# Second feed-forward layer of the first phase as three products of rounded parts

## The edit

From the second tile on, the second layer of the first phase is three products: high x high, low x high, high x low. ScalarE copies each gelu block into a rounded high part, GpSimd subtracts it in place into the low part (GL0, over PG), and both take the same of MD once, after the first tile (MDL over MD). The high parts live in rows of OA, V, WQ and WK that are free then. Half of the high weights is later overwritten in V, so GpSimd carries it by way of XTH to W2 for the last phase, whose own rounding by VectorE is gone. The first of the four blocks does all sixteen products that need no low gelu part ahead of the eight that do.

```diff
@@ -68,6 +68,7 @@
 
 K_FIRST = {c: min(n for n, (_, a) in enumerate(CH) if a == c) for c in range(NT)}
 FIRST_ROWS = 4
+FIRST_V = NB - 2 * BT
 
 
 MX0 = [[(CH.index((j, c)), qs) for c in range(j, -1, -1) for qs in range(BT) if CH.index((j, c)) < AHEAD]
@@ -102,7 +103,10 @@
 def program(nc, x, w_exp_t, up_w, outer, down_w, w_con, b_con, down_b, wq, wk, wv, wo, out):
     ctx = ExitStack()
     with ctx:
+        AT_BYTE = {}
+
         def sb(name, shape, dt=f32):
+            AT_BYTE[name] = nc.sbuf_base
             return ctx.enter_context(nc.sbuf_tensor(name, shape, dt))
 
         def sem(name):
@@ -181,8 +185,7 @@
             return TURNS[n - 2] if n >= 2 else None
 
         GH, GL = (t[:, :].rearrange("p (b t) -> p b t", b=HB) for t in (KT, QT))
-        MDH = W2[:, :, :, :, :].rearrange("p a w k d -> p (a w k d)")[:, 0:HB * D].rearrange("p (b d) -> p b d", b=HB)
-        MDL = X2[:, :, :, :].rearrange("p a k t -> p (a k t)").rearrange("p (b d) -> p b d", b=HB)
+        KEPT = W2[:, :, :, :, :].rearrange("p a w k d -> p (a w k d)")[:, 0:HB // 2 * D]
 
         CK, CQ, NK, NQ = KT[0:NEXT, :], QT[0:NEXT, :], KT[NEXT:P, :], QT[NEXT:P, :]
 
@@ -194,6 +197,28 @@
 
         COPY = [oa[:, 5 * DK * TILE + i * TILE:5 * DK * TILE + (i + 1) * TILE] for i in range(C_BUFFERS)]
         OT, SUMS, XT2B = [wide(i) for i in range(2)], [wide(2 + i) for i in range(2)], wide(4)
+
+        def rounded_at(name, home, first, n):
+
+            return nc.alloc_sbuf_tensor_at(name, [P, n], f32, offset=AT_BYTE[home] + 4 * first)
+
+        GH0_OA = rounded_at("GH0_OA", "OA", BT * D, (HB - 2) * TILE)
+        GH0_V = rounded_at("GH0_V", "V", FIRST_V * H * DV, 2 * TILE)
+        MDH_V = rounded_at("MDH_V", "V", FIRST_V * H * DV + 2 * TILE, HB // 2 * D)
+        MDH_Q, MDH_K = (rounded_at(f"MDH_{w}", w, 0, DK * D) for w in ("WQ", "WK"))
+        MDL_ALL = rounded_at("MDL", "MD", 0, HB * D)
+        GL0_ALL = rounded_at("GL0", "PG", 0, HB * TILE)
+
+        def pieces(t, w, n):
+            return [t[:, i * w:(i + 1) * w] for i in range(n)]
+
+        GH0, GL0 = pieces(GH0_OA, TILE, HB - 2) + pieces(GH0_V, TILE, 2), pieces(GL0_ALL, TILE, HB)
+        MDH_HOMES = [MDH_Q[:, :], MDH_K[:, :]] + pieces(MDH_V, DK * D, 2)
+        MDH0 = [b for t in MDH_HOMES for b in pieces(t, D, 2)]
+        MDH = MDH0[0:HB // 2] + pieces(KEPT, D, HB // 2)
+        MDL = pieces(MDL_ALL, D, HB)
+        GH2, GL2 = ([t[:, b, :] for b in range(HB)] for t in (GH, GL))
+        XTH_ALL = XTH[:, :, :].rearrange("p k t -> p (k t)")
 
         def fold_scratch(t):
             w, a = t[:, 0:W_LEN], FOLD_A
@@ -249,6 +274,7 @@
         mx_ps, mx_red, m_step, mt_ev = (sem(n) for n in ("mx_ps", "mx_red", "m_step", "mt_ev"))
         os_ev, out_done = sem("os_ev"), sem("out_done")
         mdh_rdy, mdl_rdy, gl_rdy = sem("mdh_rdy"), sem("mdl_rdy"), sem("gl_rdy")
+        gh_rdy, mdh_kept, mdh_back, ones_rdy = (sem(n) for n in ("gh_rdy", "mdh_kept", "mdh_back", "ones_rdy"))
 
 
         passed = [sem(f"passed_{e}") for e in ("pool", "dve", "pe", "sp")]
@@ -603,8 +629,27 @@
                                         OB[:, :].unsqueeze(1).to_broadcast([P, BT, D]), ALU.add).then_inc(xb_rdy, 1)
 
             pool.wait_ge(ob_rdy, 1)
+            def low_second():
+
+                pool.wait_ge(mdh_rdy, len(MDH_HOMES))
+                pool.wait_ge(y_ps, BT + 1)
+                for i, high in enumerate(MDH_HOMES):
+                    nc.gpsimd.tensor_tensor(MDL_ALL[:, i * DK * D:(i + 1) * DK * D].bitcast(f32r),
+                                            MD[:, 2 * i:2 * i + 2, :].rearrange("p a b -> p (a b)"), high, ALU.subtract).then_inc(mdl_rdy, 1)
+
+            def low_gelu(t):
+
+                for b in range(HB):
+                    pool.wait_ge(gh_rdy, (t - 1) * HB + b + 1)
+                    nc.gpsimd.tensor_tensor(GL0[b].bitcast(f32r), G[:, b, :], GH0[b], ALU.subtract).then_inc(gl_rdy, 1)
+
             for t in range(NT):
                 add_bias(t, seq_f(t))
+                if t == 1:
+                    low_second()
+                if t:
+                    low_gelu(t)
+            nc.gpsimd.tensor_copy(XTH_ALL.bitcast(f32r), MDH_V[:, :]).then_inc(mdh_kept, 1)
 
             def copy_v(h, c):
 
@@ -651,7 +696,11 @@
 
             pool.wait_ge(v_ev, NT * BT + FREE_V)
             for c in ORDER:
+                if c == FIRST_V // BT:
+                    pool.wait_ge(ones_rdy, 1)
                 copy_v(0, c)
+            pool.wait_ge(mdh_kept, 1)
+            nc.gpsimd.tensor_copy(KEPT.bitcast(f32r), XTH_ALL).then_inc(mdh_back, 1)
             for g in range(GROUP_N):
                 for u in group_units(g):
                     mask(u)
@@ -705,6 +754,19 @@
                 act.wait_ge(mu_ps, n + 1)
                 nc.scalar.activation(MU[:, i // 2, (i % 2) * 512:(i % 2 + 1) * 512].bitcast(f32r), bank(2 + n), ACT.Copy
                                      ).then_inc(mu_ev, 1)
+            def high_gelu(t, b):
+
+                act.wait_ge(gelu_done, t * HB + b + 1 + FREE_H)
+                nc.scalar.activation(GH0[b].bitcast(f32r), G[:, b, :], ACT.Copy).then_inc(gh_rdy, 1)
+
+            def high_second():
+
+                act.wait_ge(w_low, 3)
+                act.wait_ge(md_ev, 4)
+                for i, high in enumerate(MDH_HOMES):
+                    nc.scalar.activation(high.bitcast(f32r), MD[:, 2 * i:2 * i + 2, :].rearrange("p a b -> p (a b)"),
+                                         ACT.Copy).then_inc(mdh_rdy, 1)
+
             def gelus(n, y, blocks=range(HB)):
 
                 act.wait_ge(y_ps, y * BT + 1)
@@ -715,6 +777,8 @@
                         nc.scalar.activation(GH[:, b, :].bitcast(f32r), src, ACT.Gelu, bias=GB[:, b:b + 1])
                     nc.scalar.activation(G[:, b, :], src, ACT.Gelu, bias=GB[:, b:b + 1]
                                          ).then_inc(gelu_done, 1)
+                    if 0 < n < NT and b:
+                        high_gelu(n, b - 1)
 
 
             nc.scalar.activation(SQRT_FIRST[:, :], ident[:, 0:1], ACT.Gelu)
@@ -751,6 +815,7 @@
             for t in range(NT + 1):
                 if t == NT:
                     nc.scalar.activation(SQRT_FIRST[:, :], ident[:, 0:1], ACT.Sqrt)
+                    act.wait_ge(mdh_kept, 1)
                     take_v(t - 2, range(BT - 1))
                     std(t + 1, slice(0, BT))
                     take_v(t - 2, range(BT - 1, BT))
@@ -771,11 +836,14 @@
                     high_parts(t - 1)
                 if t < NT:
                     gelus(t, t, range(H_AHEAD, HB))
+                    if t:
+                        high_gelu(t, HB - 1)
                 if t == 0:
                     take_md()
                     high_weights()
                     std(1, slice(0, NB - 2 * BT))
                     nc.scalar.activation(SQRT_FIRST[:, :], ident[:, 0:1], ACT.Gelu)
+                    high_second()
                 if t and t != NT - 1:
                     take_v(t - 1)
 
@@ -819,10 +887,10 @@
 
             for k in range(NT - 1):
                 if k:
-                    act.wait_ge(gl_rdy, k * HB)
+                    act.wait_ge(gl_rdy, (NT - 1 + k) * HB)
                 gelus(k + NT, y_f2(k) - 1)
                 std(k + NT + 3, slice(0, BT))
-            act.wait_ge(gl_rdy, (NT - 1) * HB)
+            act.wait_ge(gl_rdy, 2 * (NT - 1) * HB)
             gelus(2 * NT - 1, Y_LAST)
 
 
@@ -1089,9 +1157,11 @@
                             low_projections()
                             dve.wait_ge(at_ps, 2)
                             dve.wait_ge(w_low, 3)
-                            nc.vector.memset(V[:, :, :, DH:DV], 1.0)
+                            nc.vector.memset(V[:, 0:FIRST_V, :, DH:DV], 1.0)
                     if t == 0:
                         residual_stats(t, t)
+            dve.wait_ge(mdh_kept, 1)
+            nc.vector.memset(V[:, FIRST_V:NB, :, DH:DV], 1.0).then_inc(ones_rdy, 1)
             dve.wait_ge(v_ev, NT * BT + FREE_V)
             nc.vector.memset(O_SUM, 0.0).then_inc(att_init, 1)
 
@@ -1130,9 +1200,7 @@
             scaled(0)
             projected(0, Y_W0)
             normalize(XN, tile_at(0), None)
-            nc.vector.tensor_copy(MDH.bitcast(f32r), MD[:, :, :]).then_inc(mdh_rdy, 1)
-            dve.wait_ge(mdh_rdy, 1)
-            nc.vector.tensor_tensor(MDL.bitcast(f32r), MD[:, :, :], MDH, ALU.subtract).then_inc(mdl_rdy, 1)
+            dve.wait_ge(mdh_back, 1)
             take_transposed_parts(NT, seq_f2(0))
             for k in range(NT - 1):
                 t = tile_at(k)
@@ -1235,6 +1303,25 @@
                               start=(k == 0), stop=(k == nk - 1))
                     if k % 4 == 3:
                         for item in beside[k // 4 * 2:k // 4 * 2 + 2]:
+                            maximum0(*item)
+                last.then_inc(y_ps, 1)
+
+            def split_y_block(b, y, high, low, first, rest, n, beside=()):
+
```

(33 more changed lines are left out.)

## What the kernel has to compute

```python
x = x + 0.5 * ffn(layernorm(x))       # first phase
x = x + attention(layernorm(x))       # 16 heads of 16, causal, 4096 positions
x = x + 0.5 * ffn(layernorm(x))       # last phase

def ffn(x):                           # x 4096 x 256
    h = x @ W_exp + b_exp             # 256 -> 1024
    h = butterfly(h, up_weights)      # 10 stages of 2 x 2
    h = gelu(h + up_bias)
    h = butterfly(h, down_weights)
    return h @ W_con + b_con + down_bias   # 1024 -> 256
```

## Baseline

| | before |
|---|---|
| time, median of 3 | 1912.75 us |
| profiled execution | 1913.25 us, span 1911.5 us |
| TensorE busy | 1869.8 us (98%) |
| VectorE busy | 1634.6 us (86%) |
| ScalarE busy | 1416.7 us (74%) |
| GpSimd busy | 562.6 us (29%) |
| chain that ended last, TensorE | 94% |
| the same, TensorE's y_block line | 7% |
| 200 to 250 us: PE, DVE, ACT, POOL busy | 49.57, 29.82, 11.66, 2.40 us |

### Profiler output for the unedited kernel

How to read it: one execution, slowest core, us unless ns; L and a number is a source line. 1 busy time by engine, 2 the same in 40 slices (tenths; PEclk the granted TensorE clock), 3 DMA queues, 4 the chain that set the end, 5 groups by cost and what they waited for, 6 DMA issues and landing times.

```text
span 1911.5 us, 62638 instructions
## 1 busy us (share of the span) xinstructions
PE 1869.8 (98%) x24312; PEld 1310.3 (69%) x24312; DVE 1634.6 (86%) x3631; ACT 1416.7 (74%) x2884; POOL 562.6 (29%) x1056
## 2 busy tenths in 40 slices
PE   4999999899999999999999999999999999999999
PEld 3788888666666666666666666666666666679998
DVE  7756666799999999999999999999999999747662
ACT  5312221589898998989999998999999899875433
POOL 4100100032232333223233322323332232235444
PEclk9999999899999999999999999999999999999999
DMA  7111221212112111211121121111112121101110
GB/s 204 52 54 53 76 82 54 79 42 54 40 51 45 48 46 41 56 40 51 47 47 45 41 55 41 52 47 46 46 41 55 42 52 34 56 26 67 67 45 23
DMA packets 82840, 102.43 MB, mean 54 GB/s; under 512 B 16752, under 2 KB 45168, under 8 KB 82544
## 3 DMA queue, kind: packets, MB, share of 16 engines
q1 hardware_dynamic: 81920, 98.03, 18.3%
q10 hardware_dynamic: 624, 0.40, 0.1%
HBM read 68.46 MB, written 29.36 MB: 51 GB/s over the span
## 4 chain that ended last, share of the span: by engine, by line
PE 94%; DVE 3%; ACT 1%; DMA 1%; POOL 0%; issue 0%; SPq 0%; POOLq 0%; ACTq 0%; DVEq 0%
PE PS L1385 31%; PE PS L1369 30%; PE PS L1254 9%; PE PS L1204 8%; PE PS L1234 7%; PE PS L1433 5%; PE PS L1310 1%; PE PS L1170 1%; PE PS L1228 1%; DVE OA L1008 1%; DMA PG<-w_exp_t 1%; ACT OA L698 0%; POOL QT L667 0%; DVE OA L912 0%; ACT OA L742 0%
## 5 line engine op out<-in xcount | busy, mean ns | idle before, releaser
L788 ACT ACTIVATE PG<-PS 128x512 f32<-128x512 f32 (+3 forms) x2304 | 1135.0, 568 | 113.3 <-PE PS L1369 84.6
L1032 DVE TENSOR_REDUCE MXP<-PS 128x1 f32<-128x512 f32 x1686 | 1041.5, 681 | 23.7 <-PE PS L1254 16.8
L1254 PE MATMUL PS<-KT,QT 48*128 48x512 f32 (+5 forms) x2304 | 782.6, 430 | 2.7 <-DVE MXP L1032 2.2
L1369 PE MATMUL PS<-QT,KT 50*128 50x512 f32 (+3 forms) x2304 | 732.2, 423 | 2.1 <-DMA QT<-MT 1.5
L1385 PE MATMUL PS<-PG,VH 128*17 128x128 f32 x16896 | 652.8, 275 | 0.5 <-POOL PG L623 0.2
L1385 PEld LDWEIGHTS PS<-PG,VH 128*17 128x17 f32 x16896 | 432.8, 97 | 201.9 <-issue 178.2
L1369 PEld LDWEIGHTS PS<-QT,KT 50*128 50x128 f32 x2304 | 359.1, 184 | 271.8 <-ACT PG L788 198.6
L1254 PEld LDWEIGHTS PS<-KT,QT 48*128 48x128 f32 (+1 forms) x2304 | 373.9, 185 | 22.4 <-DVE MXP L1032 8.9
L1028 DVE CUSTOM_DVE_ANT_0 PS<-PS,MASK 128x128 f32<-128x128 f32 (+3 forms) x512 | 242.0, 511 | 38.6 <-PE PS L1254 35.8
L623 POOL TENSOR_SCALAR_AFFINE_SELECT PG<-PG 128x128 f32<-128x128 f32 x512 | 144.2, 292 | 407.4 <-ACT PG L788 396.8
L716 ACT ACTIVATE PG<-PS,GB 128x512 f32<-128x512 f32 x128 | 90.2, 706 | 154.6 <-PE PS L1204 154.6
(11 more groups left out here) (118 smaller groups left out, 1536.6 us busy)
## 6 DMA issues: line engine op xcount, KB each, us to landing
QT<-q_parts SPq DMA_DIRECT2D x256, 64.0 KB
KT<-k_parts SPq DMA_DIRECT2D x256, 64.0 KB
q_parts<-OA SPq DMA_DIRECT2D x16, 512.0 KB, 2.8
k_parts<-OA SPq DMA_DIRECT2D x16, 512.0 KB, 3.7
QT<-q_parts SPq DMA_DIRECT2D x256, 32.0 KB
KT<-k_parts SPq DMA_DIRECT2D x256, 32.0 KB
o_parts<-OS SPq DMA_DIRECT2D x128, 64.0 KB
OA<-o_parts SPq DMA_DIRECT2D x32, 256.0 KB
```

Source lines behind the costliest of these rows:

```text
L788: nc.scalar.activation(PB[u % P_BUFFERS][:, q0:TILE], bank(s_bank(u))[:, q0:TILE], ACT.Exp, scale=1.0 / DH ** 0.5).then_inc(exp_done, 1)
L1032: nc.vector.tensor_reduce(dst, bank(b), AX.X, ALU.max).then_inc(mx_red, 1)
L1254: mm(bank(b, w), q[0:rows, (BT * place(j) + qs) * P:(BT * place(j) + qs + 1) * P].bitcast(f32r), k[0:rows, c * TILE:c * TILE + w].bitcast( ...
L1369: mm(bank(s_bank(u))[:, q0:TILE], kt[0:SM, kb * P:(kb + 1) * P].bitcast(f32r), qt[0:SM, place(j) * TILE + q0:(place(j) + 1) * TILE].bitcas ...
```

## On the chip

The kernel now needs 0.8% more time.

The changed kernel took 1930.06 us, median of five runs (1927.61 to 1931.23), against 1912.75 us before. The ratio is 1.008, with a 95% interval of 1.0068 to 1.0091: it became slower by about 0.8%. The profiled execution has a span of 1929.1 us.

The account below looks back on a forecast made before the run. It took TensorE to bound the first phase: 13.9 us of matmul saving, less 1, 2, 1.7 and 2 us of costs, was stated as 9.2 us net, giving 1903.5 us, range 1897.5 to 1910.

Parts of the forecast that it names:

- The step that failed: First phase: GpSimd needs 11 us a tile for subtractions and has over 30; VectorE can follow, 1 us taken off.
- the strongest way to the other side: GpSimd and VectorE hinder each other in SBUF, low parts late, 2 us a tile, 1914 us; 0.12 within 0.2%, 0.05 slower.
- 13.9 - 1 - 2 - 1.7 - 2: Matmul saving, less VectorE's pace, held value blocks, last tile's copies and subtractions, and weight rounding plus copy back; stated as 9.2 us.
- 11 us for the low parts of the weights: Second tile: the weights' low parts take GpSimd 11 us first, so only this tile is tight.
- The saved matmul time: Second feed-forward layer, seven tiles: 0.372 us in place of 0.434 a product, 0.062 saved on 224 products, 13.9 us.
- the last tile's wait: Last tile, no transposes or value blocks between: ScalarE's copies and GpSimd's last subtractions, 1.38 us each, cost about 1.7 us.
- 2 us for held value blocks: After the last gelu two copies delay the first value eviction, holding the third value block 0.3 us: 2 us over six tiles.
- ScalarE's copies: Eight blocks a tile, near 0.60 us each; beside a 0.69 us gelu that fits TensorE's 1.36 us a block.
- The copy for the last phase: GpSimd's copy back before the first masks costs perhaps 1 us.
- the rounding moved off VectorE: Before the last phase: taking the split off VectorE gains nothing, since it was hidden.

## Afterwards

### Why the prediction was wrong

It forecast 1903.5 us; 1930.06 us was measured.

**The main cause.** GpSimd's new subtractions hold VectorE's operations whose operands all lie in SBUF. These are the small steps of the layer norm's statistics and the normalization, and TensorE's transposes for the Q, K and V projections wait for them. Most operations on four columns took 0.9 to 1.2 us in place of 0.16 while GpSimd subtracted, a normalized block 1.05 us in place of 0.41 on average, and TensorE waited 19.6 us for the normalization where it had waited 1.5 us. Two pairs of runs show that this is the cause. On a chip where the old kernel took 1915.33 us, adding subtractions that nobody reads took it to 1958.22 us; started after the normalizations, the same subtractions left it at 1914.57 us. Holding back the changed kernel's own subtractions in the same way brought it to 1907.24 us, and its first phase from 319.9 to 296.2 us, with the same instructions. The Trainium skill, page "SBUF — State Buffer", section "Who interferes with whom", says that VectorE and GpSimd share one pair of SBUF ports under an exclusive lock, and that they contend for it when a VectorE operation has two SBUF inputs, beside a GpSimd operation that reads SBUF, or runs in a two-port mode. The trace agrees: steps with two SBUF inputs were held for most of one subtraction of 1.3 us, while statistics (one input, 425 ns) and operations reading PSUM (422 and 681 ns) were not. Steps with one SBUF input and a scalar were held too; in which mode they ran no record shows. The runs show the hold; that it is this port is the page's word.

**The step that failed** is the one on GpSimd and VectorE. The prediction costed GpSimd by its own time only ("GpSimd needs 11 us a tile for them and has over 30") and VectorE by its maxima ("VectorE can follow"), each as if alone; what GpSimd's subtractions do to VectorE's layer norm had no term in the sum. It did name the two hindering each other as the strongest way to the other side, but placed the damage at the low parts coming late, as 2 us a tile and 1914 us. No wait of TensorE for a low part appears in the record. The damage was on VectorE's statistics and normalization, early in the tile, just where eight subtractions had been put behind the gelus.

**The clock** had no term in the prediction. Behind waits of 6.7 and 2.8 us the granted clock was 0.61 (84.89 to 90.73) and 0.54 (165 to 172), and the stretch up to the Q and K products took 5.8 and 6.5 us in place of 3.9 and 3.6, about 5 us in all.

**Errors in the sum.** The prediction's own terms, 13.9 - 1 - 2 - 1.7 - 2, make 7.2 us and not 9.2, so they give 1905.5 us and not 1903.5. It also counted 11 us for the low parts of the weights; they are four subtractions and took 5.0 us (71.52 to 76.54).

**The saved matmul time** was right in kind and a little small: 0.077 us a product, 17.2 us in all, where 0.062 and 13.9 us were forecast, because a rounded matmul of this width starts every 0.119 us and not every 0.124.

**The tail of the saving.** Without the hold the first phase is only 8.8 us shorter than before (subtractions cut to 16 columns) and not 17.2. Of the missing 8.4 us the records place 4.2 at the first row maxima of a tile (waits of 4.5 us, before 0.3), 1.3 at the last tile's wait for ScalarE (2.1 us, before 0.8) and 1.6 at the clock behind that wait: with the subtractions cut, the last tile's second layer took 15.1 us at a granted clock of 0.89, and in the changed kernel 13.5 us at 1.00. The trace names no releaser for the waits at the maxima; in the code these maxima are the first instructions that need the tile's Q and K parts loaded back, and with the subtractions moved the last of those loads was issued at 206.38 and TensorE went on at 211.52, so a faster second layer probably runs into the loads. That was argued, not tested; some 1.3 us are not located. That 8.8 us lies near the 9.2 us of the forecast is luck: the saving was larger than forecast and the losses were others. The prediction had the last tile's wait about right (1.7 us) and no term for the loads or the clock. Its 2 us for held value blocks did not come: the value products of a tile took 3.05 us in place of 2.98.

**ScalarE's copies** were sized well: 0.62 us each, and the hidden blocks keep their pace beside them. The copy for the last phase and the rounding moved off VectorE cost or gave nothing: the span after the first phase is 1554.5 us against 1554.4.

### What to carry to other kernels

Work on an idle engine is not free if it shares something with a busy one: before giving GpSimd work on SBUF, list what VectorE does at that moment with all its operands in SBUF, small steps above all, since most of them waited for nearly a whole GpSimd instruction here (1.2 us in place of 0.16). Place GpSimd's work beside VectorE operations that read PSUM, or behind the last SBUF-only one that the critical path needs; in this kernel two added waits on GpSimd were worth 23.7 us. And when an operation's mean time changes although its line did not, look at which engine ran beside it.

### What the runs showed of the hardware

- Most operations of 128 x 4 on VectorE took 0.9 to 1.2 us beside GpSimd's 1.3 us subtractions and 0.16 us without them, float32 and int32 alike, and two that met the change from one subtraction to the next passed in 0.15 us; BATCH_NORM_STATS2 on 128 x 256 from SBUF was not held (1.39 us for four).
- GpSimd itself was not slowed: 1310 ns a subtraction in the changed kernel's first phase, 1383 ns in its last phase.
- In the changed kernel eight 128 x 128 transposes took 1.97 us behind two of TensorE's waits (6.7 and 2.8 us), at a granted clock of 0.61 and 0.54 in the stretches given above; behind another wait of 2.8 us and those near 1.5 us they took 1.09 us.
- A full float32 product of width 256 cost 0.434 us and a rounded one 0.119 us, so three rounded ones save only 18% of a product's time.
